# The main product of the first expert layer as three one-pass products of high and low parts

## The edit

The weight of the main product is split once into a high part (a one-pass copy, made by ScalarE) and a low part (the difference, made by GpSimd), chunk by chunk in the first two rounds of the loop. Each transposed block is split in the same way: ScalarE copies the high part from SBUF behind the transposed block, and GpSimd subtracts it for the low part. The product becomes three products of four chunks each: high by high, high by low, low by high; low by low is left out. The transposed block is written to another PSUM bank than before. The new tiles lie in memory that the folded weights held earlier.

```diff
--- before.py
+++ after.py
@@ -1223,6 +1223,11 @@
             s.bq_row, s.bk_row = sb("bq_row", [P, D])[:], sb("bk_row", [P, D])[:]
         with ExitStack() as phase:
             sb = sb_in(phase)
+            sb("folded", [P, DC * D + DC * NB * P + NB * P + DC * 32])
+            s.w1h, s.w1l = sb("w1h", [P, DC, D], F32R), sb("w1l", [P, DC, D], F32R)
+            s.xmh, s.xml = sb("xmh", [P, D], F32R), sb("xml", [P, D], F32R)
+        with ExitStack() as phase:
+            sb = sb_in(phase)
             s.Q = sb("Q2", [P, 2, 4, 512], F32R)
             s.KB = sb("KB2", [P, 2, 4, 2 * P], F32R)
             s.VE = sb("VE2", [P, 2, 4, 2, 32])
@@ -1267,6 +1272,7 @@
     ag_ready, ag_taken, main_ready, main_added = (sem("mi_" + n) for n in ("ag_ready", "ag_taken", "main_ready", "main_added"))
     g_var, g_rstd, g_gap, g_exp, g_all, w_made, w_turned, w_taken, w_ready, w_added = (
         sem("mi_" + n) for n in ("g_var", "g_rstd", "g_gap", "g_exp", "g_all", "w_made", "w_turned", "w_taken", "w_ready", "w_added"))
+    w1h_done, w1l_done, xmh_done, xml_done = (sem("mi_" + n) for n in ("w1h", "w1l", "xmh", "xml"))
     WQ, WK, MT = s.wq1, s.wk1, s.mt1
     wt_loads = [(s.wkT1, t["wkT1"]), (s.bq_row, t["bq1"].broadcast_to([P, D])), (s.wqT1, t["wqT1"]), (s.bk_row, t["bk1"].broadcast_to([P, D]))]
     weight_loads = [(s.ag1[:, :, :], t["ag1"]), (s.w1f[:, :, :], t["w1f"]), (s.rows1[:, :], t["rows1"].broadcast_to([P, 368])), (s.lB1, t["lB1"]),
@@ -1383,9 +1389,12 @@
     def pe_main(pe, b):
         if b == 0:
             pe.wait_ge(dot_taken, 1)
+            pe.wait_ge(w1l_done, DC)
         pe.wait_ge(main_added, b)
-        for c in range(DC):
-            last = nc.tensor.matmul(ps[:, Y, :], X_T["M"][:, c * P:(c + 1) * P], s.w1f[:, c, :], start=(c == 0), stop=(c == DC - 1))
+        pe.wait_ge(xml_done, b + 1)
+        for k, (x, w) in enumerate(((s.xmh, s.w1h), (s.xmh, s.w1l), (s.xml, s.w1h))):
+            for c in range(DC):
+                last = nc.tensor.matmul(ps[:, Y, :], x[:, c * P:(c + 1) * P], w[:, c, :], start=(k == 0 and c == 0), stop=(k == 2 and c == DC - 1))
         last.then_inc(main_ready, 1)
 
     def pe_counts(pe):
@@ -1418,8 +1427,10 @@
     def pe_turn(pe, kind, b):
         pe.wait_ge(xn_made[kind], b + 1)
         pe.wait_ge(xt_taken, TURN[kind, b])
+        if (kind, b) == ("M", 0):
+            pe.wait_ge(rp_taken, 2)
         for c in range(DC):
-            last = nc.tensor.transpose(ps[:, XT, c * P:(c + 1) * P], X_N[kind][:, c * P:(c + 1) * P], s.ident)
+            last = nc.tensor.transpose(ps[:, T_BANK if kind == "M" else XT, c * P:(c + 1) * P], X_N[kind][:, c * P:(c + 1) * P], s.ident)
         last.then_inc(xt_ready, 1)
 
     def pe_keys(pe, h):
@@ -1626,7 +1637,18 @@
         act.wait_ge(xt_ready, TURN[kind, b] + 1)
         if b:
             TURN_READ[kind](act, b)
-        nc.scalar.activation(X_T[kind], ps[:, XT, :], ACT.Copy).then_inc(xt_taken, 1)
+        if kind == "M":
+            act.wait_ge(xml_done, b)
+        nc.scalar.activation(X_T[kind], ps[:, T_BANK if kind == "M" else XT, :], ACT.Copy).then_inc(xt_taken, 1)
+        if kind == "M":
+            act.wait_ge(xt_taken, TURN[kind, b] + 1)
+            act.wait_ge(main_ready, b)
+            nc.scalar.activation(s.xmh[:, :], X_T[kind], ACT.Copy).then_inc(xmh_done, 1)
+
+    def act_split_main(act, c):
+        act.wait_ge(weights_in, WEIGHTS_IN)
+        act.wait_ge(v_step, 4)
+        nc.scalar.activation(s.w1h[:, c, :], s.w1f[:, c, :], ACT.Copy).then_inc(w1h_done, 1)
 
     def act_keys(act, h):
         act.wait_ge(k_ready, h + 1)
@@ -1903,6 +1925,15 @@
         pool.wait_ge(moments_done["L"], NB)
         link["pool"](nc.gpsimd.tensor_scalar(s.var_eps[:, :], s.mv[:, :, 1], LN_EPS, None, ALU.add))
         nc.gpsimd.tensor_tensor(s.rstd[:, :, 0], s.var_eps[:, :], s.minus_half[:, :], ALU.pow).then_inc(rstd_done["L"], NB)
+
+    def pool_split_main(pool, c):
+        pool.wait_ge(w1h_done, c + 1)
+        nc.gpsimd.tensor_tensor(s.w1l[:, c, :], s.w1f[:, c, :], s.w1h[:, c, :].bitcast(F32), ALU.subtract).then_inc(w1l_done, 1)
+
+    def pool_main_low(pool, b):
+        pool.wait_ge(xmh_done, b + 1)
+        pool.wait_ge(main_ready, b)
+        nc.gpsimd.tensor_tensor(s.xml[:, :], X_T["M"], s.xmh[:, :].bitcast(F32), ALU.subtract).then_inc(xml_done, 1)
 
     def pool_gates_rstd(pool, h):
         pool.wait_ge(g_var, h + 1)
@@ -1969,9 +2000,15 @@
             link["pool"] = linked(pool, pool_step)
             pool_rstd_all(pool)
             for b in range(NB):
+                if b < 2:
+                    for c in range(2):
+                        pool_split_main(pool, 2 * b + c)
                 pool_rstd(pool, "M", b)
+                if b:
+                    pool_main_low(pool, b - 1)
                 if b == NB - 2:
                     pool_gates_rstd(pool, 0)
+            pool_main_low(pool, NB - 1)
             pool_gates_rstd(pool, 1)
             pool.wait_ge(t_taken, NB)
             link["pool"](nc.gpsimd.memset(VE[:, :, :, :, :], 0.0))
@@ -2141,6 +2178,7 @@
                 if b < 2:
                     for n in range(2):
                         act_folded_keys(act, DC + 2 * b + n)
+                        act_split_main(act, 2 * b + n)
                 if there(b - 2):
                     act_gates(act, b - 2)
                 if there(b - 1):
```

## The computation

```python
x = x + _L1_xattn_ref(_layernorm(x, axis=-1), ctx_4096, L1_xattn_Wq, L1_xattn_bq, L1_xattn_Wk, L1_xattn_bk)
x = x + _L1_ffn_ref(_layernorm(x, axis=-1), L1_ffn_weight, L1_ffn_lora_A, L1_ffn_lora_B, L1_ffn_gw1, ...)

# inside _L1_ffn_ref; xf is (1024, 512), weight is (512, 512)
h = xf @ gw1.T + gb1                 # gates
...
main = xf @ weight.T
tmp = jnp.einsum('ni,eir->enr', xf, lora_A)
...
out = main + lora
```

## Baseline

| | |
|---|---|
| time, median of 3 runs | 940.29 us (937.09 to 941.13) |
| the profiled execution's own time | 934.45 us |
| its span in the trace | 932.7 us |
| TensorE matmul (PE) busy | 837.7 us, 90% of the span |
| VectorE (DVE) busy | 585.4 us, 63% |
| ScalarE (ACT) busy | 331.4 us, 36% |
| GpSimd (POOL) busy | 228.6 us, 25% |
| mean granted TensorE clock | 0.96 of full speed |
| the eight main products (line 1388) in the chain that ended last | 3% of the span |

### Its profile

How to read it: one execution, slowest core, us unless ns; L and a number is a source line. 1 busy time by engine, 2 the same in 40 slices (tenths; PEclk the granted TensorE clock), 3 DMA queues, 4 the chain that set the end, 5 groups by cost and what they waited for, 6 DMA issues and landing times. The chain is left out here.

```text
span 932.7 us, 11436 instructions
## 1 busy us (share of the span) xinstructions
PE 837.7 (90%) x3910; PEld 527.6 (57%) x3910; DVE 585.4 (63%) x1017; ACT 331.4 (36%) x548; POOL 228.6 (25%) x290
## 2 busy tenths in 40 slices
PE   7889999999469999998999989987679899999986
PEld 5634444443258888887886346546545655565432
DVE  4667777773478999965555424475555666766552
ACT  2456666665132222233432232211232333433310
POOL 3444445530221222211220001013012222231221
PEclk9989999999779999999999999999799999999997
DMA  8784444400222222224223900002240011110000
GB/s 230 225 253 145 161 162 162 164 14 1 97 90 90 90 90 90 90 68 159 90 90 136 366 1 1 1 0 52 62 137 21 16 44 46 46 26 21 12 11 24
DMA packets 34166, 83.63 MB, mean 90 GB/s; under 512 B 7170, under 2 KB 13188, under 8 KB 31012
## 3 DMA queue, kind: packets, MB, share of 16 engines
q1 hardware_dynamic: 31216, 79.34, 25.9%
q10 hardware_dynamic: 2900, 3.66, 1.2%
HBM read 65.54 MB, written 2.10 MB: 73 GB/s over the span
## 5 line engine op out<-in xcount | busy, mean ns | idle before, releaser
L506 DVE TENSOR_REDUCE mx<-ps 128x4 f32<-128x512 f32 x128 | 84.3, 686 | 39.6 <-PE ps L355 38.9
L845 POOL TENSOR_TENSOR RW<-RW,RB 128x1024 f32<-128x1024 f32 (+1 forms) x28 | 53.8, 1922 | 187.4 <-DMA RB<-in_base 187.4
L455 ACT ACTIVATE PT<-ps 128x512 f32<-128x512 f32 x128 | 73.1, 597 | 48.7 <-PE ps L376 48.2
L1899 POOL TENSOR_TENSOR be_var<-be_mv,eps 128x1 f32<-128x1 f32 x40 | 7.7, 192 | 286.0 <-DVE be_mv L1795 269.4
L856 ACT ACTIVATE WH<-RB 128x1024 fp32r<-128x1024 f32 (+1 forms) x28 | 23.7, 846 | 144.1 <-DVE RB L862 105.4
L875 PE MATMUL ps<-XH,WH 128*128 128x512 f32 x224 | 69.6, 392 | 5.7 <-DVE WLO L865 5.7
L1654 ACT ACTIVATE PT<-ps 128x512 f32<-128x512 f32 x64 | 38.2, 597 | 99.8 <-PE ps L1488 99.1
L875 PE MATMUL ps<-XH,WLO 128*128 128x512 f32 x224 | 69.4, 391 | 0.0
L875 PE MATMUL ps<-XLO,WH 128*128 128x512 f32 x224 | 69.4, 391 | 0.0
L376 PE MATMUL ps<-Q,KB 128*128 128x512 f32 x128 | 65.1, 529 | 4.4 <-ACT Q L459 2.3
L355 PE MATMUL ps<-KB,Q 96*128 96x512 f32 x128 | 56.8, 458 | 11.9 <-DVE mx L506 8.8
(11 more groups left out here) (305 smaller groups left out, 1762.9 us busy)
## 6 DMA issues: line engine op xcount, KB each, us to landing
SW<-in_w SPq DMA_DIRECT2D x7, 1536.0 KB, 6.5
SB<-in_base SPq DMA_DIRECT2D x7, 1536.0 KB, 10.0
Q<-QH SPq DMA_DIRECT2D x120, 64.0 KB, 2.0
RW<-in_w SPq DMA_DIRECT2D x14, 512.0 KB, 3.6
RB<-in_base SPq DMA_DIRECT2D x14, 512.0 KB, 4.5
Q<-QL SPq DMA_DIRECT2D x60, 64.0 KB, 2.0
RW<-in_w SPq DMA_DIRECT2D x14, 256.0 KB, 2.8
RB<-in_base SPq DMA_DIRECT2D x14, 256.0 KB, 3.3
```

The lines of the kernel that those rows point to most:

```text
L455: nc.scalar.activation(s.PT[:, j % DEPTH, :], ps[:, 2 + j % 2, :], ACT.Exp, scale=SCALE).then_inc(exp_done, 1)
L506: nc.vector.tensor_reduce(s.mx[:, q, g, 0:HL], ps[:, j % 2, :].rearrange("p (h k) -> p h k", h=HL), AX.X, ALU.max).then_inc(s_taken, 1)
L845: nc.gpsimd.tensor_tensor(part(s.RW, first, p), part(s.RW, first, p), part(s.RB, first, p), ALU.subtract).then_inc(diff_done, 1)
```

## Timing with the edit

Change in run time: +1.4%.

With the change the kernel takes 954.08 us, median of 4 runs (949.15 to 955.62), against 940.19 us before (4 runs, 937.09 to 941.13): a ratio of 1.0144, 95% interval 1.0101 to 1.0188. The change makes it slower by about 13.9 us. The profiled execution took 953.47 us, its span is 951.7 us.

The account below looks back on a forecast made before the run. The prediction took TensorE to set the text stage's loop over eight blocks; costs of 4.5 + 9.7 + 1.3 us less gains of 5.1 us give about 10.4 us more: 951 us, between 945 and 959.

Parts of the forecast that it names:

- The product gets shorter: Main product in each text-stage block: from 3.60 us to 2.87 us, 0.73 us less per block, seven gains counted, 5.1 us.
- The copy into the high part delays the text product: ScalarE's extra copy of x precedes the copy the text product awaits: about 0.65 us later in seven blocks, 4.5 us.
- The low part comes late: GpSimd makes it after the next block's reciprocal deviation: main product 1.5 us late, six blocks whole, one half, 9.7 us.
- Weight copies: Of four weight copies, one in each of the first two rounds delays a text product: 1.3 us.
- A lower clock: More idle time may also lower the granted clock; no size given.
- The second bank frees nothing: The turn (transposed block) in another PSUM bank still waits for every copy before it, so no gain.

## Looking back

### Why the prediction was right

The main cause: GpSimd does its work in program order, and the change put the low part of each block behind a reciprocal deviation that can only be made after the text product of the next block. In a steady round the high part lay ready for about 4 us before GpSimd began the low part, and TensorE waited for the low part before every main product, 12.9 us in all. With that one operation moved ahead of the deviation the wait is down to 0.7 us and the kernel took 939.52 us instead of 954.08 us; before the change it took 938.58 us beside the former and 940.19 us beside the latter.

The forecast was 951 us, 10.4 us more than before; measured were 954.08 us, 13.9 us more. Step by step:

- **The product gets shorter: right, but counted too large.** Forecast was a gain of 0.73 us per block in seven blocks, from the step of 0.225 us that one-pass products had in the feed-forward stage. In the steady rounds the product fell from 3.43 to 2.84 us, a gain of 0.59 us: the first four products went at 0.25 us each, the others at 0.23 us. The Trainium skill, FP8 and Floating Point Precision, section TensorE Precision Notes, says that a full float32 product is four passes through the array. The traces agree: one such product of 128x128 by 128x512 took two instructions of 0.43 us, 0.86 us in all, against 0.23 to 0.25 us for a one-pass product. By that page's count, as an estimate, three one-pass products save one pass in four, 0.86 us of 3.43; 0.59 us came.
- **The copy into the high part delays the text product: right.** Forecast were 0.65 us in seven blocks. The wait before the text product went from 0.75 to 1.40 us in the steady rounds. With the copy moved behind that of the text weights the wait was 0.75 us again and the kernel took 948.99 us.
- **The low part comes late: right, and the largest term.** Forecast was a start of the main product 1.5 us late. It started 5.18 us after the text product instead of 3.61 us, 1.57 us later, of which 1.42 us show as idle time before it. The eight waits make 12.9 us, of which 1.75 us stood before the change as a wait for VectorE; 11.1 us are new, where 9.7 us were forecast. Under-sized were the last blocks: the product of block 5 waited 1.90 us, for there TensorE has no more transposes to do between the text product and the scores, and that of block 6 waited 3.07 us, for there it has no scores either.
- **Weight copies: right.** Two rounds were to lose 0.65 us each; the first text product waited 1.40 us instead of 0.88 us, and the second 2.06 instead of 0.89 us, the latter with 0.65 us of the copy of x in it. That makes about 1.0 us against 1.3 us.
- **A lower clock: named without a size.** In the trace of the change it fell in the last rounds of the loop (below), and the products of blocks 5 and 6 (4.12 and 4.30 us instead of 2.84 us) and the transposes between them took 3.0 us longer than at the full clock. Before the change it had fallen in the last round, where gates and product of block 7 took 1.5 us longer. In the trace with the transposed block written to its old PSUM bank the clock was full there and the loop 2.3 us shorter than in that of the change, yet the median was 954.03 us; what the clock costs the median is not shown.
- **The second bank frees nothing: right.** With the transposed block in its old bank the time was 954.03 us.

The sum of the traces, from the start of the first text product to that of the first key product behind the loop: 5.1 us of longer waits before seven text products (the first one's 0.5 us lie ahead of that stretch), 11.1 us of new waits before eight main products, less 2.9 us by which the eight products got shorter together, and 0.6 us more in gates and transposes. That is the 13.9 us by which the stretch grew. (The gates took 0.17 us longer where a wait followed them, 1.2 us in all, and those of block 7 took 0.8 us less.)

Two terms made the forecast too low. The larger is the gain: seven times 0.73 us, 5.1 us, were counted, and 2.9 us came. Five products got about 0.6 us shorter each; those of blocks 5 and 6 got 0.7 us longer each at the lower clock, and that of block 7 1.3 us shorter, since it had run in part at the lower clock before. The other is the wait for the low part, 11.1 us against 9.7. The copies of ScalarE went a little the other way: 5.8 us were forecast for x and the weight, 5.1 us stand in the stretch.

Windows of three traces (us; busy us and instructions of PE, of PE's weight loads, DVE, ACT and POOL; granted clock, DMA share, GB/s): the last rounds of before, those of after, and those of the kernel with the transposed block in its old bank:

```profile
601.00:609.00 8.00, 7.31 (x33) 4.63 (x33) 4.89 (x15) 1.36 (x6) 1.75 (x3) 1.00 0.01 2
609.00:624.00 15.00, 12.16 (x37) 7.12 (x38) 10.75 (x33) 1.65 (x6) 1.80 (x4) 0.89 0.00 0
```

```profile
602.00:612.00 10.00, 7.20 (x41) 5.69 (x41) 4.19 (x8) 2.70 (x7) 1.96 (x3) 1.00 0.00 0
612.00:624.00 12.00, 8.67 (x38) 6.74 (x39) 5.82 (x15) 2.04 (x6) 3.02 (x4) 0.86 0.01 1
624.00:640.00 16.00, 11.50 (x47) 8.71 (x47) 12.50 (x33) 2.04 (x5) 3.32 (x4) 0.89 0.00 0
```

```profile
612.00:620.00 8.00, 6.60 (x37) 5.18 (x36) 2.67 (x7) 1.39 (x3) 0.19 (x1) 1.00 0.00 0
620.00:640.00 20.00, 12.15 (x58) 9.10 (x58) 14.91 (x39) 4.08 (x11) 6.14 (x7) 1.00 0.00 1
```

TensorE's granted clock is full (2.4 GHz) through the steady rounds before and after the change; after it, TensorE is busy for 7.2 of 10 us there. It falls, in part to 1.2 GHz, in the last rounds of both: before the change between 609 and 624 us, where TensorE had waited 1.75 us, and after it between 612 and 640 us, where it had waited 1.90 us and then 3.07 us (the first four products behind the latter took 1.84 us instead of 1.00 us). With the transposed block in its old bank TensorE waited the same 1.90 and 3.06 us and the clock stayed full from 612 to 640 us, so these waits alone do not decide it.

### What to carry to other kernels

A new small operation on an engine that is mostly idle still waits for everything in front of it in that engine's program. Place it by when its inputs are ready and when its result is wanted, and look at what the instruction ahead of it waits for: here the engine was busy for 25% of the span, and the place of one operation alone was worth 13 us. And a gain of 0.6 us per round is gone as soon as one operation of that size is set ahead of a copy that the bounding engine waits for: with the low part in its better place and the high part still ahead of the text copy, a round took 8.49 us, the same as before the change.

Look also at what waits. TensorE waits for the low part ahead of all twelve instructions, though only the last four read it. The other eight take 1.93 us (576.67 to 578.60) and the steady wait is 1.42 us, so as an estimate a wait set ahead of the last four would be hidden in the steady rounds with GpSimd's order left as it is. No run tested this.

### What the runs showed that was not expected

VectorE is held up while GpSimd subtracts. Two of its instructions in the timeline of before, and then those in the timeline of after:

```profile
605.35 0.29 DVE L1732 TENSOR_TENSOR gates_weights<-gates_weights 128x128 f32<-128x128 f32 x1
...
613.46 1.22 DVE L1744 TENSOR_TENSOR gates_weights<-gates_weights,hidden_weights 128x1024 f32<-128x1024 f32 x1
```

```profile
615.81 1.30 POOL L1936 TENSOR_TENSOR xml<-xnT,xmh 128x512 fp32r<-128x512 f32 x1
616.03 1.23 DVE L1754 TENSOR_TENSOR gates_weights<-gates_weights 128x128 f32<-128x128 f32 x1
...
617.26 1.17 PE L1397 MATMUL ps<-w1h,xmh 128*128 128x512 f32 x4 [1.90 <-POOL xml L1936]
...
627.61 1.33 POOL L1936 TENSOR_TENSOR xml<-xnT,xmh 128x512 fp32r<-128x512 f32 x1
627.86 2.17 DVE L1766 TENSOR_TENSOR gates_weights<-gates_weights,hidden_weights 128x1024 f32<-128x1024 f32 x1
```

The product of gate values at 616.03 (128x128) takes 1.23 us where the same instruction took 0.29 us before the change, and that at 627.86 (128x1024) takes 2.17 us instead of 1.22 us. The first ends 0.15 us behind the subtraction, the second 1.09 us behind it. VectorE's normalisation of 128x512 took 1.47 us beside the subtraction and 0.55 us without. The normalisation cost nothing in the steady rounds: the transposes that read it, which followed the main product at 579.51, had no idle time before them. In the last two rounds, where VectorE also takes the gates, what it lost may have counted; no run separates it. The Trainium skill, SBUF — State Buffer, section Who interferes with whom, says that a VectorE instruction with two inputs in SBUF contends with a GpSimd instruction that reads SBUF, that one in a mode using two ports contends with GpSimd too, and that whichever starts first keeps the shared ports for its whole length while the other blocks. For the two products, which have two such inputs, the trace agrees (0.29 to 1.23 us, 1.22 to 2.17 us): both started second and ended behind the subtraction, though by 0.13 to 0.14 us less than their length alone. The normalisation has one tensor input; that it was held too (0.55 to 1.47 us) is shown, but not whether it ran in such a mode.
